# Borders between stages: down weights prepared inside the first token group, row statistics aggregated ahead of the border, weight splits reordered

## What was changed

In `attention0` and `ffn0`, the aggregation (`bn_aggr`) of 28 of the 32 tiles is issued earlier: in the two steps behind the last tile, and inside the last group's loop over the hidden layer. In `ffn0`, scaling and splitting the down weights move into the first group's loop (two slices in each of four turns), the last two banks of up and gate weights are scaled back to back, and the first tokens' transposes wait for two scaled banks instead of eight. In the preparing block of `attention1`, both halves of Wq are split ahead of Wk, and GpSimd's split of Wk waits for Wq's.

```diff
--- before.py
+++ after.py
@@ -145,6 +145,7 @@
 
         parts_of_heads = [[rotated(slot, qk) for qk in range(2)] for slot in range(2)]
         AHEAD, BEHIND = 3, 3
+        EARLY = T - 4
 
         @block.sync
         def _(sp):
@@ -546,6 +547,12 @@
                 have(dve, s["bout_added"], t + 1)
                 dve.tensor_tensor(x_sb[:, t, :], b_vo[:, D:2 * D], x_sb[:, t, :], ALU.add).then_inc(s["res_done"], 1)
 
+            def early_statistics(i):
+
+                dve.wait_ge(s["stat_done"], EARLY)
+                for t in range(i * EARLY // 2, (i + 1) * EARLY // 2):
+                    dve.bn_aggr(mv[:, t, :], stats[:, t, :]).then_inc(s["mv_done"], 1)
+
             def row_stats(t):
                 have(dve, s["res_done"], t + 1)
                 dve.bn_stats(stats[:, t, :], x_sb[:, t, :]).then_inc(s["stat_done"], 1)
@@ -577,13 +584,15 @@
                     shift_scores(t, 1)
                 if isinstance(t, int) and 0 <= t < PARTS - 1:
                     first_stats(t + 1)
+                if isinstance(t, int) and T <= t < T + 2:
+                    early_statistics(t - T)
                 if isinstance(t, int) and t == PARTS - 1:
                     dve.wait_ge(s["first_mv"], T)
                     dve.wait_ge(s["rstd_done"], PARTS)
 
             steps(dve, even, odd)
             dve.wait_ge(s["stat_done"], T)
-            for t in range(T):
+            for t in range(EARLY, T):
                 dve.bn_aggr(mv[:, t, :], stats[:, t, :]).then_inc(s["mv_done"], 1)
             dve.wait_ge(s["mv_done"], T)
 
@@ -693,6 +702,7 @@
                  "xln_done", "xT_done", "xT_high", "xT_split", "gate_done", "up_done", "silu_done", "h_done",
                  "h_high", "h_split", "down_done", "res_done", "stat_done", "mv_done", "sign_set")
         s = {n: sem("b_" + n) for n in names}
+        EARLY = T - GT
         W_BANKS = 2 * KD * 2
         D_BANKS = FT // 2
         block = stack.enter_context(nc.Block())
@@ -757,7 +767,7 @@
             def transpose_tokens(g):
                 have(pe, s["xln_done"], GT * (g + 1))
                 if is_first(g):
-                    have(pe, s["wH_scaled"], W_BANKS)
+                    have(pe, s["wH_scaled"], KD)
                 have(pe, s["xT_split"], KD * g)
                 for k in range(KD):
                     for i in range(GT):
@@ -822,10 +832,9 @@
                 have(act, s["wH_scaled"], n + 1)
                 cols = slice(c * BANK, (c + 1) * BANK)
                 act.copy(w_hi[:, kc, cols], w_sc[:, kc, cols]).then_inc(s["w_high"], 1)
-            def high_down():
-                for f in range(FT):
-                    have(act, s["d_scaled"], f + 1)
-                    act.copy(d_hi[:, f, :], dT[:, f, :]).then_inc(s["d_high"], 1)
+            def high_down(f):
+                have(act, s["d_scaled"], f + 1)
+                act.copy(d_hi[:, f, :], dT[:, f, :]).then_inc(s["d_high"], 1)
 
             def high_tokens(g):
                 have(act, s["xT_done"], g + 1)
@@ -844,6 +853,9 @@
                         if f == 1:
                             have(act, s["down_done"], 2 * g)
                         act.copy(hT_hi[:, f - 1, :], hid[:, (f - 1) % 2, :]).then_inc(s["h_high"], 1)
+                    if is_first(g) and 0 < f <= FT // 2:
+                        high_down(2 * f - 2)
+                        high_down(2 * f - 1)
 
             def group(g):
                 gates(g)
@@ -851,7 +863,6 @@
                     high_tokens(g + 1)
 
             high_tokens(0)
-            high_down()
             groups(act, group)
 
         @block.vector
@@ -901,15 +912,19 @@
                 dve.scalar_tensor_tensor(out=dT[:, f, :], in0=dH[:, 1, f, :], scalar=sign_dp[:, f:f + 1], in1=dscale_row[:, :],
                                          op0=ALU.mult, op1=ALU.mult).then_inc(s["d_scaled"], 1)
 
-            for f in range(FT):
-                if f % 4 == 0:
-                    scale_up_gate(6 + f // 4)
-                scale_down(f)
+            scale_up_gate(6)
+            scale_up_gate(7)
 
             def low_tokens(g):
                 for k in range(KD):
                     have(dve, s["xT_high"], KD * g + k + 1)
                     dve.tensor_tensor(xT_lo[:, k, :], b_x[k][:, :], xT_hi[:, k, :].bitcast(F32), ALU.subtract).then_inc(s["xT_split"], 1)
+
+            def early_statistics(f):
+                if f == 0:
+                    dve.wait_ge(s["stat_done"], EARLY)
+                for t in range(min(GT * f, EARLY), min(GT * (f + 1), EARLY)):
+                    dve.bn_aggr(mv[:, t, :], stats[:, t, :]).then_inc(s["mv_done"], 1)
 
             def hidden(g):
                 for f in range(FT + 1):
@@ -919,6 +934,11 @@
                         have(dve, s["up_done"], n + 1)
                         have(dve, s["h_split"], n - 1)
                         dve.tensor_tensor(hid[:, f % 2, :], b_up[f % 2][:, :], sg[:, f % 2, :], ALU.mult).then_inc(s["h_done"], 1)
+                    if is_first(g) and f < FT // 2:
+                        scale_down(2 * f)
+                        scale_down(2 * f + 1)
+                    if isinstance(g, int) and g == G - 1 and f < FT:
+                        early_statistics(f)
                     if f > 0:
                         have(dve, s["h_high"], n)
                         dve.tensor_tensor(hT_lo[:, f - 1, :], hid[:, (f - 1) % 2, :], hT_hi[:, f - 1, :].bitcast(F32), ALU.subtract).then_inc(s["h_split"], 1)
@@ -1051,11 +1071,10 @@
                 act.preload_act_table_set("natural_log_exp_and_others")
                 norm_scales(act, mv, T, rstd, eps_col, lnv, s["rstd_done"])
                 act.wait_ge(shared["attention1_in"], 16 * 4)
+                for k in range(KD):
+                    act.copy(wq[0][:, k, :], wq_raw[:, k, :]).then_inc(s["wq_high"], 1)
                 act.copy(wk[0][:, :], wk_raw[:, :]).then_inc(s["wk_high"], 1)
-                act.copy(wq[0][:, 0, :], wq_raw[:, 0, :]).then_inc(s["wq_high"], 1)
                 for n in range(MB):
-                    if n == MB // 2:
-                        act.copy(wq[0][:, 1, :], wq_raw[:, 1, :]).then_inc(s["wq_high"], 1)
                     have(act, s["m_done"], n + 1)
                     act.copy(product(wm[0], n), banks[(n + 4) % 8][:, :]).then_inc(s["m_high"], 1)
 
@@ -1073,10 +1092,9 @@
                 normalise(dve, 1, 1)
                 dve.wait_ge(s["g_in"], 32)
                 dve.tensor_tensor(gain[:, 0:1], gain[:, 0:1], gain[:, 1:2], ALU.mult).then_inc(s["g_set"], 1)
-                low_queries(0)
+                for k in range(KD):
+                    low_queries(k)
                 for n in range(MB):
-                    if n == MB // 2 + 1:
-                        low_queries(1)
                     have(dve, s["m_high"], n + 1)
                     dve.tensor_tensor(product(wm[1], n), banks[(n + 4) % 8][:, :], product(wm[0], n).bitcast(F32), ALU.subtract).then_inc(s["m_split"], 1)
 
@@ -1086,6 +1104,7 @@
                 pool.memset(shared["blank"][:, D:ROW].bitcast(U32), T * P).then_inc(s["blanked"], 1)
                 pool.wait_ge(s["blanked"], 1)
                 pool.wait_ge(shared["attention1_in"], 16 * 4)
+                pool.wait_ge(s["wq_split"], KD)
                 pool.wait_ge(s["wk_high"], 1)
                 pool.tensor_tensor(wk[1][:, :], wk_raw[:, :], wk[0][:, :].bitcast(F32), ALU.subtract).then_inc(s["wk_split"], 1)
```

## The program it belongs to

```python
x = x + _L0_xattn_ref(_layernorm(x), ctx, pos, pos, Wq, Wkv, Wout, bout)         # 32 heads of 8, rotary positions
x = x + _L0_ffn_ref(_layernorm(x), ...)                                            # 256 -> 1024 -> 256
x = x + _L1_xattn_ref(_layernorm(x), ctx, Wq, Wk, Wv, Wo, gq, gk)                # 16 heads of 128, RMS-normed q and k
x = x + _L1_ffn_ref(_layernorm(x), router_w, ...)                                  # one of 8 experts, and a shared one

# _L0_ffn_ref
x = fwht(x * SU_ug) / SCALE
x = silu(x @ W_gate.T * (Wscale_ug[INTER:] * SCALE)) * (x @ W_up.T * (Wscale_ug[:INTER] * SCALE))
x = fwht(x * SU_dp) / SCALE
x = x @ W_down.T * (Wscale_dp * SCALE)
```

## Where the time went without the edit

| what | before |
|---|---|
| median of three runs | 1824.87 us (1823.2 to 1828.46) |
| the profiled execution, its own time | 1822.66 us |
| its span in the trace | 1820.8 us |
| TensorE, weight loads, VectorE, ScalarE, GpSimd busy | 91%, 75%, 70%, 59%, 29% |
| TensorE busy, granted clock, from 460 to 480 us | 13.08 of 20 us, 0.74 |
| the same from 480 to 500 us | 18.57 of 20 us, 1.00 |
| the same from 780 to 800 us | 8.61 of 20 us, 0.71 |
| aggregation at the end of `ffn0` (L948, x32), from 766.26 us | 2.22 us |
| last bank of up and gate weights, low part on GpSimd (L957), from 467.05 us | 1.58 us |
| a gate or up matmul before 474.4 us, and after | starts 0.43 us apart, then 0.23 us |
| hidden product (L921, 128x512) on VectorE | 0.69 us |
| low part of Wq, one of two (L1066) on VectorE, from 777.81 and 783.00 us | 2.28 us each |
| high part of Wq or Wk, one 2048-column copy on ScalarE | 1.88 to 1.92 us |

### One profiled run, no edit

The page is one execution under the profiler, slowest core; times in us unless marked ns, Lnnn a source line. Parts: engine busy times, 40 slices in busy tenths (PEclk is TensorE's granted clock), DMA queues, the critical chain, the costliest instruction groups (busy, mean ns, idle before and its releaser), DMA issues. The chain is left out here.

```text
span 1820.8 us, 43782 instructions
## 1 busy us (share of the span) xinstructions
PE 1660.9 (91%) x15290; PEld 1365.5 (75%) x15290; DVE 1283.0 (70%) x2638; ACT 1065.9 (59%) x2303; POOL 522.3 (29%) x501
## 2 busy tenths in 40 slices
PE   4788888887899999869999999999999999989998
PEld 3666666665688888748888888888888888868665
DVE  5999999995634443467877778787778787766333
ACT  3677777774322322357777777777777777656222
POOL 2666776672300000011111111111111111116566
PEclk9899999997899999989999999999999999999999
DMA  5000000001300000050000000000000000013442
GB/s 170 6 7 6 4 6 6 6 2 51 139 1 0 0 0 0 7 169 16 14 9 14 14 14 14 14 7 14 14 14 14 14 7 15 7 36 136 139 120 81
DMA packets 68030, 59.69 MB, mean 33 GB/s; under 512 B 16762, under 2 KB 63998, under 8 KB 67328
## 3 DMA queue, kind: packets, MB, share of 16 engines
q1 hardware_dynamic: 62688, 46.26, 8.9%
q0 software_dynamic: 5280, 12.61, 2.1%
HBM read 42.03 MB, written 18.65 MB: 33 GB/s over the span
## 5 line engine op out<-in xcount | busy, mean ns | idle before, releaser
L1439 POOL TENSOR_TENSOR c_pn<-c_prob,c_rden 128x256 f32<-128x256 f32 x128 | 78.6, 614 | 644.6 <-DVE c_rden L1385 644.6
L1256 PE MATMUL c_b_out<-c_wm,c_pc 128*128 128x256 f32 x1536 | 215.5, 289 | 0.1
L1364 DVE TENSOR_REDUCE c_ssq<-c_sq 128x4 f32<-128x512 f32 x256 | 169.5, 680 | 52.6 <-ACT c_sq L1295 42.8
L1206 PE MATMUL c_b_q<-c_wq,c_xT 128*128 128x512 f32 x768 | 202.6, 399 | 0.0
L1256 PEld LDWEIGHTS c_b_out<-c_wm,c_pc 128*128 128x128 f32 x1536 | 189.9, 188 | 11.8 <-issue 0.2
L1206 PEld LDWEIGHTS c_b_q<-c_wq,c_xT 128*128 128x128 f32 x768 | 146.0, 190 | 35.6
L1308 ACT ACTIVATE c_qkT<-c_b_t,c_gain 128x512 f32<-128x512 f32 x128 | 88.0, 688 | 107.7 <-PE c_b_t L1217 107.7
L841 ACT ACTIVATE b_sg<-b_gate 128x512 f32<-128x512 f32 x64 | 38.3, 598 | 191.4 <-PE b_gate L779 191.2
L616 POOL TENSOR_TENSOR a_probT<-a_probT_f,a_probT 128x1024 f16<-128x1024 f32 x64 | 136.6, 2135 | 11.7 <-ACT a_probT L396 11.7
L1217 PE MATMUL c_b_t<-ident_sb,c_qk 128*128 128x128 f32 x1024 | 133.8, 273 | 5.7 <-DVE c_qk L1369 5.6
L1382 DVE TENSOR_REDUCE c_den<-c_prob 128x4 f32<-128x256 f32 x128 | 53.8, 420 | 102.1 <-ACT c_prob L1316 102.1
(11 more groups left out here) (289 smaller groups left out, 4262.5 us busy)
## 6 DMA issues: line engine op xcount, KB each, us to landing
expert_rows_in<-blank_row SPq DMA_DIRECT2D x39, 128.5 KB, 2.7
d_ring<-expert_rows_in SPq DMA_DIRECT2D x39, 128.5 KB, 2.3
x_sb<-in_x SPq DMA_DIRECT2D x4, 1024.0 KB, 8.8
c_ctx_k<-in_ctx SPq DMA_DIRECT2D x64, 64.0 KB, 2.3
token_base<-x_sb SPq DMA_DIRECT2D x8, 512.0 KB, 3.0
a_ctx<-in_ctx SPq DMA_DIRECT2D x32, 64.0 KB, 1.8
next_weights<-in_L_xattn_Wo SPq DMA_DIRECT2D x1, 2048.0 KB, 8.5
next_weights<-in_L_xattn_Wq SPq DMA_DIRECT2D x1, 2048.0 KB, 12.8
```

Source lines behind the costliest of these rows:

```text
L1206: mm = pe.matmul(b_q[:, :], xT[a][:, k * P:(k + 1) * P], wq[b][:, k, cols], start=(m == 0), stop=(m == 3 * KD - 1))
L1256: mm = pe.matmul(b_out[:, 0:D], pc[a][:, ch.c % 2, h, :], wm[b][:, ch.c * CH + h, :], start=(ch.c == 0 and h == 0 and m == 0), stop=(ch.c ...
L1364: dve.tensor_reduce(ssq[:, i * CH:(i + 1) * CH], sq[:, i, :].rearrange("p (h d) -> p h d", d=HD1), AX.X, ALU.add).then_inc(s["ssq_done"], 1)
L1439: pool.tensor_tensor(pn[:, :, :], prob[:, ch.c % 2, :, :], rden[:, :].unsqueeze(2).broadcast_to([P, CH, SEQ]), ALU.mult).then_inc(s["pn_do ...
```

## Timing with the edit

New time over old: 0.9911, so faster.

The changed kernel takes 1810.02 us (median of five runs, 1808.51 to 1813.31) against 1828.37 us of the kernel before (1823.2 to 1828.72). The ratio is 0.9911 with a 95% interval of 0.9893 to 0.9928, so it is 0.89% faster, 13 to 20 us. In the experiments' 30 runs of the kernel before, its median was 1824.16 us. The two profiled executions differ by 1820.8 - 1807.6 = 13.2 us of span; what follows explains these 13.2 us.

The account below looks back on a forecast made before the run. At the borders no engine is full; a chain of small steps sets the time while TensorE waits. Savings of 3.9 + 3.7 (4.2 less 0.5) + 2.6 = 10.2 us gave 1814.5 us, range 1810 to 1819 us.

Parts of the forecast that it names:

- the four places: Four chains of small steps to shorten: ends of `attention0` and `ffn0`, preparations of `ffn0` and `attention1`; 10.2 us in sum.
- Aggregation: Ends of `attention0` and `ffn0`: four tiles stay, 0.28 us, 28 fall into VectorE's waits; 1.9 us saved at each, 3.9 us together.
- Start of the gate in `ffn0`: Preparation of `ffn0`: transposes follow the last Hadamard product, GpSimd's low parts end last; gate near 466.2 instead of 470.40, 4.2 us saved.
- VectorE's fuller turns: First group of `ffn0`: eight scalings in four turns give VectorE 2.9 to 3.0 us against TensorE's 2.8 us; 0.5 us taken off.
- the way to the other side: First group of `ffn0`: stalls keep TensorE on half clock through 96 matmuls, 19 us lost, about 1832 us; slower had chance 0.03.
- The clock: Gate of `ffn0`: TensorE's shorter idle time might let the granted clock stay high; up to 2 us more, outside the sum.
- Preparing block of `attention1`: GpSimd's split of Wk beside eight low products, somewhat slowed, ending near 784.5 instead of 787.1; 2.6 us saved.

## Looking back

### Why the prediction held, and where its terms were off

**Main cause.** The time fell because TensorE stopped waiting for badly ordered steps of other engines at the borders and in the two preparations. By the traces, the distance to the first gate matmul of `ffn0` fell by 4.32 us, the preparing block of `attention1` by 4.32 us, and the two borders with the aggregation by 1.83 and 1.92 us, of 13.2 us in all. In `ffn0` the last bank of weights was scaled behind four down scalings of 3.27 us, and the first tokens' transposes waited for that bank; both are now free of it. In `attention1` VectorE was held: its normalisations, which read SBUF alone, stood under GpSimd's split of Wk for 4.52 us and took 0.73 us once they no longer did. Put alone into the kernel before, the early aggregation brought 3.72 us at its borders, the preparation of `ffn0` 4.31 us, the reordered splits 3.88 us; alone they made the kernel 0.29%, 0.25% and 0.20% faster.

**The whole.** 1814.5 us was forecast, as 10.2 us below the then median of 1824.87; 1810.02 us was measured, 0.02 us inside the range of 1810 to 1819 us, with 13.2 us less in the profile. The direction and the four places were right; the sum was too small, and that the median still lies in the range is luck: two of the five runs lie below it.

**Aggregation, forecast 3.9 us.** Right: 28 of 32 tiles no longer stand at the end of a block; they went into VectorE's waits for TensorE, and in the last group of `ffn0` each turn with four of them still left VectorE 1.25 us of such a wait, after 1.51 us. The four that stay took 0.38 us and not 0.28 us, so 3.75 us came at the two borders.

**Start of the gate in `ffn0`, forecast 4.2 us.** The forecast was that the first tokens' transposes would follow TensorE's last Hadamard product and GpSimd's low parts of the weights would end last. Right, with 4.32 us, and for the reason given: the gate is now released by GpSimd's third low part, though the tokens' split ends only 0.10 us ahead of it. How much of it belongs to the early transposes and how much to the last bank's place was not tried apart.

**VectorE's fuller turns, forecast to cost 0.5 us.** With two down scalings in each of four turns, a turn was to take VectorE 2.9 to 3.0 us, more than TensorE's 2.8 us. This term was mis-sized, and it was nothing. A down scaling was priced at 0.8 us from a stretch in which two of four were held under GpSimd's splits. In the first group GpSimd's splits of the down weights hold one of the two in each of three turns, so that the pair takes 1.35 us, 0.68 us each; in the first turn, without such a split, the pair took 0.87 us. VectorE still waits for TensorE in each turn. The changed kernel's first group, on VectorE alone:

```profile
471.80 0.69 DVE L936 TENSOR_TENSOR b_hid<-b_up,b_sg 128x512 f32<-128x512 f32 x1 [1.32 <-PE b_up L789]
472.41 1.35 DVE L912 SCALAR_TENSOR_TENSOR b_dT<-next_weights,b_sign_dp,b_dscale_row 128x256 f32<-128x256 f32 x2
473.68 0.68 DVE L944 TENSOR_TENSOR b_hT_lo<-b_hid,b_hT_hi 128x512 fp32r<-128x512 f32 x1
474.59 0.69 DVE L936 TENSOR_TENSOR b_hid<-b_up,b_sg 128x512 f32<-128x512 f32 x1 [0.23 <-PE b_up L789]
```

A turn is 474.59 - 471.80 = 2.79 us, TensorE's own 2.8 us, with 0.23 us of idle time in it. So the way to the other side, a TensorE kept on half its clock by VectorE, did not come either. Nor does TensorE depend on the work's place in the loop: with the eight scalings in front of the loop the gate began as soon (29.36 us behind the block's first matmul, against 29.68 us), and TensorE did not wait for the later VectorE in the group's gate and up products.

**The clock, forecast to give up to 2 us more** if TensorE's shorter idle time let the granted clock stay high into the gate. It gave nothing that can be told from scatter. TensorE's idle time right ahead of the gate was 3.41 us, where it had been 4.93 and 2.00 us with the transposes between them, and the gate still started at half the clock: its matmuls began 0.43 us apart for 3.5 us (granted clock 0.53 there), after 4.0 us in the kernel before. The stretch to the first down product shrank by 0.33 us, to 26.48 us; with the aggregation moved alone, which leaves this stretch as it was, it took 26.51 us.

**Preparing block of `attention1`, forecast 2.6 us.** This term missed most: 4.32 us. The forecast put the end of Wq's low parts 10.0 us behind the block's first matmul, and 5.5 us behind that the end of GpSimd's split of Wk and VectorE's eight low products, "side by side, somewhat slowed". Both steps were mis-sized. The low parts ended 8.97 us behind the block's first matmul, 1.0 us sooner; 0.5 us of that come from the 16 transposes ahead of them, which TensorE made in 3.12 us in place of 3.65. And split and products are not slowed at all, 4.53 us for the split, as before, and 0.61 us for each product, so that both were done 13.8 us behind the first matmul and not 15.5.

The mechanism behind it is wider than the forecast had it, for what decides is where VectorE reads. In the kernel before, two normalisations from SBUF stood under the split, 4.52 us in place of 0.73. From the first normalisation to the last low product VectorE took 13.78 us before and 9.99 us after: the 3.79 us between them are that hold, and with the earlier transposes they make up the 4.32 us. When only the normalisations were put ahead of the split, a low part of Wq, from SBUF as well, took 6.48 us in place of 2.28, the block grew from 18.88 to 19.77 us, and the kernel's time did not change (ratio 1.0, 0.999 to 1.0009). Beside products that read PSUM the same split took its 4.53 us and they their 0.61 us. The new wait of GpSimd for Wq's low parts is not what gives this: without it the kernel was as fast (ratio 0.9912), since ScalarE rounds Wq first, so that GpSimd's split starts second, and it was then GpSimd that was held, for 0.72 us.

**What stays open.** The timed ratio means 13 to 20 us, and against the 1824.16 us of 30 other runs of the kernel before, 1810.02 us is 14.1 us less. The two traces give 13.2 us, the three parts alone 11.9 us by their traces and 13.5 us by their times. Nothing in the traces shows more than 13.2 us, and the interval just holds it. A single trace cannot settle it: the spans of the three parts alone fell by 1.3, 5.1 and 1.8 us, less than their changed stretches did in two of them, as the stretches that were left alone scatter too, the last one by up to 2.3 us.

### What to carry to other kernels

The readings here are of one kernel. Ahead of a border, list what the last engine still does there and whether its inputs were ready long before; such work fits into waits inside the stage. In a preparation, put the work that the first product needs ahead of the rest, on each engine. Lay GpSimd's elementwise work beside VectorE instructions that read PSUM, and move the whole run of SBUF-only instructions out of its way; here, moving only the first ones let the next one wait (6.48 us in place of 2.28).

### What the runs showed of the hardware

- VectorE instructions that work from SBUF alone made almost no headway while GpSimd's tensor_tensor, also from SBUF, ran: a tensor_tensor of 2048 columns took 6.48 us against 2.28, beside 4.53 us of GpSimd's time, and two tensor_scalar of 256 columns 4.52 us against 0.73. When VectorE had started first, GpSimd waited instead (5.25 against 4.53 us). Instructions that read one operand from PSUM kept their 0.61 us.
- How long TensorE stays on half its clock at the start of the same gate differed from run to run: 3.5 to 5.7 us, and in one run its matmuls began 0.23 us apart for the first 1.1 us before they fell to 0.43 us. Between two runs with the same program there, 3.5 and 5.7 us of it, the first down product came 26.51 and 27.51 us behind the gate's start, a difference as large as that of a small change in that place.
